# A transformer block on eight cores: memsets moved from GpSimd to VectorE and ScalarE, and a table load moved

## The chip, the cores and the metric

The kernel runs on the eight cores of one Trainium2 chip, the same program on each. The cores share no data: each computes its own 512 of the 4096 tokens. The metric is the device time of the slowest core in microseconds (us), the median of three runs.

## The reference

x has four sequences of 1024 tokens and 128 channels. What is computed, cut to what matters:

```python
xn = layernorm(layernorm(x)) * ln_g + ln_b          # two norms, one behind the other
q, k, v = xn @ Wq + bq, xn @ Wk + bk, xn @ Wv + bv  # 16 heads of 8 channels
x = x + softmax(q k^T / sqrt(8)) v                  # over the 1024 keys of the sequence
u = layernorm(x)
h_s = sum of 2 shared experts, each gelu(rmsnorm(u) @ W1 + b1) @ W2 + b2      # hidden 512
h_r = the 2 best of 8 routed experts, weighed by sigmoid(u @ centroids) / sum
x = x + u + h_s + h_r
```

## The kernel before

A core gets the whole sequence (1024 tokens, its own 512 first) and answers for its own. Five engines run instruction lists of their own, in the order of the code, and wait for one another by semaphores; the order is written out by hand. Tensors in SBUF have 128 partitions.

The work has three stages. **The prologue** (to about 28 us) norms x (two halves of four tiles of 128 tokens), turns it to channels by tokens (`xnT`), projects q, k and v, and splits q and k into three bfloat16 parts each (`q_parts`, `k_parts`) whose products add up to a float32 product. The parts must then be stacked: a pair of heads gets a tile of 128 partitions in `qs` and `ks`, with six products of 8 channels for each head and, in between, rows of zeros in `qs` and of ones in `ks`. Three of the eight pairs (`BUILT`) are stacked by TensorE with a matrix of zeros and ones, `pick`, which GpSimd fills: it clears `pick` and copies pieces of the identity into it (line 484). The other five pairs go through DRAM: SP, SyncE's queue, stores the parts and loads them into `qs` and `ks` in the new order (lines 424 to 436), on top of what GpSimd's memsets have put there. **The attention** (to about 125 us) takes 64 steps: TensorE computes scores into PSUM, VectorE takes their maxima (line 826), TensorE computes shifted scores, ScalarE the exponentials (line 693), TensorE the weighing with `vst`, which holds v, a column of ones for the sum and zeros. **The experts** follow.

Norming one half of x goes, on VectorE: statistics (line 740), aggregation (747), variance plus epsilon (753); the root on ScalarE (608); reciprocal and shift on VectorE (758, 762); then one pass per tile, `xn` = x times scale plus shift, three of four tiles on VectorE (768), one on ScalarE (614). TensorE then turns the four tiles (1099) and VectorE applies the affine weights (775, from PSUM). TensorE projects q, the first half of k (1105) and v (1111). Then comes the second half of x in the same way. Parts: ScalarE writes part 0 (626), VectorE the remainder (797), ScalarE part 1 (631), VectorE part 2 (803). ScalarE and TensorE then build the first three pairs (650, 1136).

GpSimd's list in the prologue, all at the top of its code: the identities (466 to 470), `zeros` (472), `pick` (475, 484), `acc` (487), in which the experts are summed, `before` (488, 490), a triangle for the routing, then memsets of `qs` (495), `ks` (496), `mparts` (497) and `vst` (498, 499). None of the last ones waits for anything. Later it splits each maximum into parts (`split_max`, 529 to 532) and splits expert weights (`split_w`). VectorE's first instruction is the memset of `cold` (732); with that tile TensorE multiplies to keep its clock up (1088). ScalarE loads the table of the square root with a small use of it (602), and that of the exponential behind the sixth of the nine builds (655).

```python
G.memset(qs[:, BUILT:, :].bitcast(F32), 0.0).then_inc(ones_set, 1)        # L495
G.memset(ks[:, BUILT:, :].bitcast(F32), TWO_ONES).then_inc(ones_set, 1)   # L496
```

Of the kernel before, what the change touches and what calls it, by code (L numbers as in the profile page):

```python
# [20 lines left out]
F32 = mybir.dt.float32  # L21
# [3 lines left out]
ALU = mybir.AluOpType  # L25
# [6 lines left out]
H, DH = 16, 8  # L32
# [52 lines left out]

BUILD_BEHIND = (0, 1, 2, 3, 4, 5)

DVE_TILES = (3, 2)
# [88 lines left out]
def held(ins, sem, count):  # L177

    if count > 0:
        ins._wait_ge(sem, count)  # L180
    return ins


def transformer_block(nc, x, consts, picks, w1, w2, out):
    with ExitStack() as ctx:
# [10 lines left out]
        def sem(name):  # L196
            return ctx.enter_context(nc.semaphore(name))
# [102 lines left out]
        ident_ready = sem("ident_ready")  # L300
        ones_set = sem("ones_set")
        cold_set = sem("cold_set")
# [90 lines left out]

        W_EARLY = 4
        W_OF_UNIT = {0: 2, 1: 3, 2: 3, 3: 3, **{u: 4 for u in (*range(4, 11), 14)}, 15: 7}
        ROUTED = [n for n, (e, _, _) in enumerate(FFN[:DIRECT]) if e >= E_SHARED]

        @block.sync
        def _(sp):
# [28 lines left out]

            sp.wait_ge(ones_set, 2)
            sp.wait_ge(q_out, 16 * PARTS)  # L430
# [33 lines left out]
        def _(pool):  # L464
# [9 lines left out]

            G.memset(pick[:, :, :, :, :].bitcast(F32), 0.0).then_inc(pick_zeroed, 1)
            pool.wait_ge(pick_zeroed, 1)
            pool.wait_ge(ident_ready, 2)
            for side, places in enumerate((Q_AT, K_AT)):
                for part, at in enumerate(places):
                    for p in range(BUILT):  # L480
# [5 lines left out]

            G.memset(acc[:, :], 0.0).then_inc(acc_cleared, 1)
            G.memset(before[:], 1.0).then_inc(before_set, 1)
            pool.wait_ge(before_set, 1)
            G.affine_select(out=before[:], in_=before[:], compare_op=ALU.is_gt, fill=0.0, base=0,  # L490
                            pattern=[[1, E_ROUTED], [-1, E_ROUTED]], channel_multiplier=0
                            ).then_inc(before_ready, 1)


            G.memset(qs[:, BUILT:, :].bitcast(F32), 0.0).then_inc(ones_set, 1)  # L495
            G.memset(ks[:, BUILT:, :].bitcast(F32), TWO_ONES).then_inc(ones_set, 1)  # L496
            G.memset(mparts[:, :, :, :].bitcast(F32), 0.0).then_inc(mparts_zeroed, 1)
            G.memset(vst[:, :, :, DH + 1:], 0.0)
            G.memset(vst[:, :, :, DH:DH + 1], 1.0).then_inc(vst_padded, 1)

# [67 lines left out]
            for u in range(UNITS):  # L568
                split_max(u)
                for i in ROOTS_OF_UNIT.get(u, ()):  # L570
                    root_step(i)
                for n in range(weights, weights + W_OF_UNIT.get(u, 0)):
                    split_w(n)
                weights += W_OF_UNIT.get(u, 0)

# [21 lines left out]
        def _(act):  # L597
# [3 lines left out]
            act.wait_ge(zeros_set, 1)  # L601
            A(loaded[:, 0:1], zeros[:, 0:1], ACT.Sqrt)

            def ln_roots(i):
# [23 lines left out]
            def part1(n):  # L628
                act.wait_ge(rest_done, n + 1)
                dst = q_parts[:, 1, :] if n == 0 else k_parts[:, 1, (n - 1) * HALF:n * HALF]  # L630
                nc.scalar.copy(dst, rest[:, n, :]).then_inc(part1_done, 1)
# [5 lines left out]
            part1(0)  # L637
            part1(1)
            part0(2)
            part1(2)  # L640
# [11 lines left out]
            for n in range(BUILT * BUILDS):  # L652
                keep_build(n)
                if n == 2 * BUILDS - 1:
                    A(loaded[:, 1:2], zeros[:, 0:1], ACT.Exp)

# [72 lines left out]
        def _(dve):  # L729
            V = nc.vector  # L730

            V.memset(cold[:], 0.0).then_inc(cold_set, 1)


# [242 lines left out]

            dve.wait_ge(vst_padded, 1)
            for s in range(STEPS * UNITS):
# [103 lines left out]
        def _(pe):  # L1083
# [109 lines left out]
            def weigh(m, c):  # L1193
# [3 lines left out]
                if c == 0:  # L1197
                    if m == 0:
                        pe.wait_ge(v_ready, 2)

                    after(pe, o_copied, m)
# [209 lines left out]
```

## Time and profile before

| what | us |
|---|---|
| median of three runs | 190.92 |
| lowest, highest | 190.67, 196.07 |
| the profiled execution | 188.91 |
| its span on the slowest core (core 7), first to last instruction | 187.0 |
| its spans on the other cores | 180.5 to 186.8 |
| busy in the span: TensorE, VectorE, ScalarE, GpSimd | 168.6, 154.2, 140.7, 91.6 |

All rows of the trace are from the profiled execution. Times of rows count from the start of the core's own span. What lies around the span is 188.91 - 187.0 = 1.9 us. PE is TensorE, DVE VectorE, ACT ScalarE, POOL GpSimd.

### The profile page before, as it was taken

The page shows a single profiled execution, that of the slowest core. Times are in us where ns is not written, and L with a number is a line of the kernel's source. Part 1 is how long each engine was busy: PE and PEld are TensorE (multiplying, and loading weights), DVE is VectorE, ACT ScalarE, POOL GpSimd, SP SyncE. Part 2 cuts the span into 40 slices and gives each one's busy share as a digit, 9 for nine tenths or more (in the row PEclk, how much of TensorE's full clock was granted, in tenths as well). Part 3 has the DMA queues.
Part 4 walks back from the last instruction along what each step waited for, and adds up shares of the span by engine and source line. Part 5 has one row for each costly group of instructions (what it writes and reads, how often), then busy time and mean ns, then how long its engine had stood idle before and what let it go on. Part 6 is the DMA issues. An engine that isn't in the chain of part 4 may idle for free.

```text
span 187.0 us, 4319 instructions; the slowest of 8 cores (180.5 to 187.0 us)
## 1 busy us (share of the span) xinstructions
PE 168.6 (90%) x1479; PEld 97.1 (52%) x1479; DVE 154.2 (82%) x287; ACT 140.7 (75%) x308; POOL 91.6 (49%) x193
## 2 busy tenths in 40 slices
PE   6408889999999999999999998999999999999991
PEld 2104442233333333334333344679999888889980
DVE  1696649999999999998999952849997996598993
ACT  3100657699999999996979989799967899877850
POOL 7990000468778888888044688311143410045430
PEclk9955999999999999999999999999999999999999
DMA  4880047133699000000000000007000000700001
GB/s 106 226 289 4 2 124 191 57 100 103 168 266 306 3 4 0 0 4 2 4 0 5 0 0 5 0 5 210 14 4 0 2 0 5 221 5 0 4 28 32
DMA packets 8958, 11.67 MB, mean 62 GB/s; under 512 B 712, under 2 KB 5288, under 8 KB 8936
## 3 DMA queue, kind: packets, MB, share of 16 engines
q1 hardware_dynamic: 8936, 11.39, 21.3%
q8 instruction: 12, 0.20, 0.4%
q14 instruction: 10, 0.08, 0.1%
HBM read 9.63 MB, written 1.75 MB: 61 GB/s over the span
## 4 chain that ended last, share of the span: by engine, by line
PE 60%; DVE 16%; issue 10%; ACT 9%; DMA 2%; POOL 1%; POOLq 0%; DVEq 0%; ACTq 0%
PE bank L1206 16%; PE bank L1186 9%; DVE halfmax L826 6%; PE slot L1158 5%; ACT probs L693 5%; PE slot L1265 4%; PE bank L1320 4%; PE slot L1273 4%; PE slot L1272 4%; PE bank L1323 3%; PE bank L1322 3%; DMA x_res<-x 2%; DVE hid_low L1003 2%; PE slot L1105 2%; PE bank L1218 1%
## 5 line engine op out<-in xcount | busy, mean ns | idle before, releaser
L826 DVE TENSOR_REDUCE halfmax<-slot 128x2 f32<-128x1024 f32 x64 | 75.0, 1218 | 2.8 <-PE slot L1158 2.5
L693 ACT ACTIVATE probs<-bank 128x512 f32<-128x512 f32 x128 | 69.7, 599 | 8.4 <-PE bank L1186 4.7
L1003 DVE TENSOR_TENSOR hid_low<-hid,hid_high 128x256 fp32r<-128x256 f32 (+1 forms) x68 | 37.0, 568 | 8.7 <-ACT hid_high L717 8.0
L1206 PE MATMUL bank<-probs,vst 128*32 128x256 f32 x512 | 39.4, 389 | 1.1 <-ACT o_sb L667 1.0
L712 ACT ACTIVATE hid<-slot,given 128x256 f32<-128x256 f32 (+1 forms) x68 | 32.0, 513 | 6.1 <-PE slot L1273 6.0
L1186 PE MATMUL bank<-qs,ks 64*128 64x256 bf16 x256 | 27.4, 275 | 0.7 <-ACT probs L693 0.4
L1158 PE MATMUL slot<-ks,qs 64*128 64x512 bf16 x128 | 25.5, 379 | 1.0 <-DVE halfmax L826 0.9
L582 POOL TENSOR_TENSOR acc<-acc,gated 128x256 f32<-128x256 f32 (+1 forms) x11 | 11.0, 1004 | 28.4 <-DVE gated L1027 28.4
L717 ACT CAST hid_high<-hid 128x256 fp32r<-128x256 f32 (+1 forms) x55 | 23.3, 459 | 0.0
L1186 PEld LDWEIGHTS bank<-qs,ks 64*128 64x128 bf16 x256 | 8.6, 94 | 26.8 <-ACT probs L693 19.0
L1320 PE MATMUL bank<-hid_high,w_high 128*128 128x256 f32 (+1 forms) x68 | 21.2, 312 | 0.5 <-DVE hid_low L1003 0.5
L1265 PE MATMUL slot<-rT_high,w_high 128*128 128x256 f32 (+1 forms) x68 | 21.1, 311 | 0.0
L1323 PE MATMUL bank<-hid_high,w_low 128*128 128x256 f32 (+1 forms) x68 | 20.5, 302 | 0.0
L1273 PE MATMUL slot<-rT_high,w_low 128*128 128x256 f32 (+1 forms) x68 | 20.5, 302 | 0.0
L1322 PE MATMUL bank<-hid_low,w_high 128*128 128x256 f32 (+1 forms) x68 | 20.5, 301 | 0.0
L1272 PE MATMUL slot<-rT_low,w_high 128*128 128x256 f32 (+1 forms) x68 | 20.4, 301 | 0.0
L1206 PEld LDWEIGHTS bank<-probs,vst 128*32 128x32 f32 x512 | 10.9, 108 | 16.8 <-ACT probs L693 9.0
L529 POOL TENSOR_TENSOR mparts<-negmax,zeros 128x4 bf16<-128x4 f32 x16 | 3.4, 212 | 32.4 <-DVE negmax L831 32.4
L588 POOL TENSOR_SCALAR hid_high<-hid 128x256 fp32r<-128x256 f32 x13 | 6.6, 509 | 16.1 <-ACT hid L712 16.0
L1320 PEld LDWEIGHTS bank<-hid_high,w_high 128*128 128x128 f32 x68 | 12.8, 189 | 1.7 <-DVE hid_low L1003 1.2
L1265 PEld LDWEIGHTS slot<-rT_high,w_high 128*128 128x128 f32 x68 | 12.9, 189 | 1.5 <-ACT hid L712 0.7
L520 POOL TENSOR_TENSOR w_low<-w_raw,w_high 128x512 fp32r<-128x512 f32 x10 | 12.7, 1272 | 1.2
(167 smaller groups left out, 259.3 us busy)
## 6 DMA issues: line engine op xcount, KB each, us to landing
w_raw<-w SPq DMA_DIRECT2D x20, 256.0 KB, 6.9
gate_in<-gates_scr SPq DMA_DIRECT2D x2, 640.0 KB, 6.0
ks<-k_scr SPq DMA_DIRECT2D x10, 96.0 KB
gate_in<-gates_scr SPq DMA_DIRECT2D x2, 384.0 KB, 5.7
x_res<-x SPq DMA_DIRECT2D x2, 256.0 KB, 4.6
k_scr<-k_parts SPq DMA_DIRECT2D x1, 480.0 KB, 3.6
qs<-q_scr SPq DMA_DIRECT2D x10, 48.0 KB
k_scr<-k_parts SPq DMA_DIRECT2D x1, 320.0 KB, 4.2
```

The costliest lines, as they stand in the source:

```text
L693: held(A(probs[:, u % PROBS_RING, 2 * d + a, :], exp_bank(m), ACT.Exp, scale=SCALE), s2_full, m + 1).then_inc(exp_done, 1)
L712: held(A(hid[:, n % 2, k, 0:size], up_ps[k][:, 0:size], ACT.Gelu, bias=column("b1", e * HCH + k)), up_full, HCH * n + k + 1).then_inc(gelu ...
L826: held(V.tensor_reduce(halfmax[:, u % 2, :, tile, half], max_slot[max_item(s) % SLOTS][:, :, :], AX.X, ALU.max), s1_full, 2 * (s + 1)).the ...
L1003: ins = V.tensor_tensor(hid_low[:, n % 2, k, 0:size], hid[:, n % 2, k, 0:size], hid_high[:, n % 2, k, 0:size].bitcast(F32), ALU.subtract)
L1158: ins = mm(max_slot[max_item(s) % SLOTS][:, a, :], qs[rows, p, at:at + P], ks[rows, p, half * HALF:(half + 1) * HALF], start=True, stop=True)
L1186: ins = mm(exp_bank(m)[:, i * QUERIES:(i + 1) * QUERIES], ks[rows, p, c * P:(c + 1) * P], qs[rows, p, g * QUERIES:(g + 1) * QUERIES], star ...
L1206: last = mm(o_ps[VCOLS * h:VCOLS * (h + 1), 0:QUERIES], vst[:, c, head, :], probs[:, u % PROBS_RING, c // 2 * 2 + a, at], start=(c == 0), ...
L1265: ins = mm(up_ps[k][:, 0:size], high, rT_high[:, cs], start=True, stop=False)
L1272: mm(up_ps[k][:, 0:size], high, rT_low[:, cs], start=False, stop=False)
L1273: mm(up_ps[k][:, 0:size], low, rT_high[:, cs], start=False, stop=True).then_inc(up_full, 1)
L1320: held(mm(result, high, hid_high[:, n % 2, k, 0:size], start=(k == 0), stop=False), low_done, HCH * n + k + 1)
L1322: mm(result, high, hid_low[:, n % 2, k, 0:size], start=False, stop=False)
```

## The change

`pick` is cleared by VectorE (1152 words of 4 bytes for each partition), and so are the three pairs 3 to 5 of `ks` (1536 words filled), both right behind `cold`. GpSimd clears `qs` where `pick` was, and waits with pairs 6 and 7 of `ks`, with `mparts` and with the column of ones of `vst` until the last part of the keys is ready. The zeros of `vst` are copied by ScalarE from `zeros`, behind its first table load. `acc` and `before` move into the attention, behind the split of unit 11 (of 16). The table of the exponential is loaded ahead of part 0 of the keys' second half. The wait for `vst` goes from VectorE's first maximum to TensorE's first weighing, and SP waits for `qs_zeroed` and both fills of `ks` instead of `ones_set`.

```diff
+FILLED = 6
+        CLEAR_AT = 11
 # SP
-            sp.wait_ge(ones_set, 2)
+            sp.wait_ge(qs_zeroed, 1)
+            sp.wait_ge(ks_filled, 2)
 # GpSimd
-            G.memset(pick[:, :, :, :, :].bitcast(F32), 0.0).then_inc(pick_zeroed, 1)
+            G.memset(qs[:, BUILT:, :].bitcast(F32), 0.0).then_inc(qs_zeroed, 1)
...
-            G.memset(acc[:, :], 0.0).then_inc(acc_cleared, 1)
-            G.memset(before[:], 1.0).then_inc(before_set, 1)
-            pool.wait_ge(before_set, 1)
-            G.affine_select(out=before[:], in_=before[:], compare_op=ALU.is_gt, fill=0.0, base=0,
...
-            G.memset(qs[:, BUILT:, :].bitcast(F32), 0.0).then_inc(ones_set, 1)
-            G.memset(ks[:, BUILT:, :].bitcast(F32), TWO_ONES).then_inc(ones_set, 1)
+            pool.wait_ge(parts_ready, 3)
+            G.memset(ks[:, FILLED:, :].bitcast(F32), TWO_ONES).then_inc(ks_filled, 1)
             G.memset(mparts[:, :, :, :].bitcast(F32), 0.0).then_inc(mparts_zeroed, 1)
-            G.memset(vst[:, :, :, DH + 1:], 0.0)
             G.memset(vst[:, :, :, DH:DH + 1], 1.0).then_inc(vst_padded, 1)
+            def clear_later():
+                G.memset(acc[:, :], 0.0).then_inc(acc_cleared, 1)
+                G.memset(before[:], 1.0).then_inc(before_set, 1)
+                held(G.affine_select(out=before[:], in_=before[:], compare_op=ALU.is_gt, fill=0.0, base=0,
...
                 split_max(u)
+                if u == CLEAR_AT:
+                    clear_later()
 # ScalarE
             A(loaded[:, 0:1], zeros[:, 0:1], ACT.Sqrt)
+            pads = vst[:, :, :, DH + 1:].rearrange("p t h c -> p (t h) c")
+            nc.scalar.copy(pads, zeros[:, 0:1].unsqueeze(2).to_broadcast(list(pads.shape))).then_inc(vst_padded, 1)
...
             part1(1)
+            A(loaded[:, 1:2], zeros[:, 0:1], ACT.Exp)
             part0(2)
...
                 keep_build(n)
-                if n == 2 * BUILDS - 1:
-                    A(loaded[:, 1:2], zeros[:, 0:1], ACT.Exp)
 # VectorE
             V.memset(cold[:], 0.0).then_inc(cold_set, 1)
+            V.memset(pick[:, :, :, :, :].bitcast(F32), 0.0).then_inc(pick_zeroed, 1)
+            V.memset(ks[:, BUILT:FILLED, :].bitcast(F32), TWO_ONES).then_inc(ks_filled, 1)
...
-            dve.wait_ge(vst_padded, 1)
 # TensorE, before the first weighing
+                        pe.wait_ge(vst_padded, 2)
```

GpSimd's list in the prologue, from the identities to the first split of a maximum. Before:

```order
L470 AFFINE_SELECT identb<-identb 128x128
L472 MEMSET zeros 128x8
L475 MEMSET pick 128x1152
...
L484 TENSOR_SCALAR pick<-identb 128x2x8 x3
L487 MEMSET acc 128x512
L488 MEMSET before 128x64
L490 AFFINE_SELECT before<-before 128x64 [waits before_set]
L495 MEMSET qs 128x1280
L496 MEMSET ks 128x2560
L497 MEMSET mparts 128x256
L498 MEMSET vst 128x128x23
L499 MEMSET vst 128x128
```

And after:

```order
L475 AFFINE_SELECT identb<-identb 128x128
L477 MEMSET zeros 128x8
L480 MEMSET qs 128x1280
...
L489 TENSOR_SCALAR pick<-identb 128x2x8 x3
L494 MEMSET ks 128x1024 [waits parts_ready]
L495 MEMSET mparts 128x256
L496 MEMSET vst 128x128
```

Behind the copies into `pick` stand three memsets that wait for the parts, instead of eight instructions that wait for nothing outside GpSimd.

VectorE's list from its start to the three passes over x. Before:

```order
L732 MEMSET cold 128x512
L740 BN_STATS stats<-x_res 128x6 [waits x_in0]
L740 BN_STATS stats<-x_res 128x6 x3
L747 BN_AGGR moments<-stats 128x2 [waits bn_done]
L747 BN_AGGR moments<-stats 128x2 x3
L753 TENSOR_SCALAR small<-moments 128x4 [waits aggr_done]
```

And after:

```order
L740 MEMSET cold 128x512
L742 MEMSET pick 128x1152
L743 MEMSET ks 128x1536
L751 BN_STATS stats<-x_res 128x6 [waits x_in0]
L751 BN_STATS stats<-x_res 128x6 x3
L758 BN_AGGR moments<-stats 128x2 [waits bn_done]
```

Two memsets now stand ahead of the first statistics.

ScalarE's list between part 1 of the queries and the first build, after the change (before, line 602's use of the root is followed at once by the root at 608, and the exponential stands at 655 behind the sixth build):

```order
L609 ACTIVATE loaded<-zeros 128x1 [waits zeros_set]
L611 COPY vst<-zeros 128x128x23
L617 ACTIVATE small<-small 128x4 [waits ln_var]
...
L640 CAST k_parts<-rest 128x512 [waits rest_done]
L648 ACTIVATE loaded<-zeros 128x1
L635 ACTIVATE k_parts<-bank,given 128x512 [waits qk_full]
L640 CAST k_parts<-rest 128x512 [waits rest_done]
L658 CAST qs<-bank 128x512 [waits build_full]
```

The copy into `vst` stands ahead of the root, and the table load of the exponential ahead of part 0 of the keys' second half.

## Rows read from the trace of the kernel before

**Rows 1.** The cores: span and mean granted clock of TensorE (1 is 2.4 GHz).
```profile
core 0: 181.8 us, clock 0.987
core 1: 184.0 us, clock 0.979
...
core 7: 187.0 us, clock 0.972
```
**Rows 2.** Chain of waits, core 7, 0 to 34 us: start us, us, what.
```profile
8.33 0.05 DVE xn L768
8.38 5.58 issue
```
**Rows 3.** VectorE's timeline, core 7: start us, us, instruction, count, idle before.
```profile
1.24 0.48 DVE L732 MEMSET cold<- 128x512 bf16 x1 [1.24 <-PEq L1363]
5.33 0.87 DVE L740 BATCH_NORM_STATS2 stats<-x_res 128x6 f32<-128x128 f32 x4 [3.61 <-DMA x_res<-x]
...
8.07 6.22 DVE L768 TENSOR_SCALAR xn<-x_res,small 128x128 f32<-128x128 f32 x3
...
21.66 0.80 DVE L775 TENSOR_SCALAR xnT<-slot,given 128x512 f32<-128x512 f32 x1
...
28.19 1.23 DVE L826 TENSOR_REDUCE halfmax<-slot 128x2 f32<-128x1024 f32 x1 [1.34 <-PE slot L1158]
```
**Rows 4.** GpSimd's timeline, core 7.
```profile
3.41 3.22 POOL L484 TENSOR_SCALAR pick<-identb 128x48 bf16<-128x48 bf16 x18 [0.23 <-POOL pick L475]
...
13.59 0.31 POOL L499 MEMSET vst<- 128x128 f32 x1
```
**Rows 5.** VectorE's timeline, core 0.
```profile
10.03 1.10 DVE L753 TENSOR_SCALAR small<-moments 128x4 f32<-128x4 f32 x1
...
22.95 1.23 DVE L826 TENSOR_REDUCE halfmax<-slot 128x2 f32<-128x1024 f32 x1 [1.79 <-PE slot L1158]
```
**Rows 6.** GpSimd's timeline, core 0.
```profile
8.88 2.23 POOL L496 MEMSET ks<- 128x2560 f32 x1
```
**Rows 7.** VectorE's timeline, core 1.
```profile
23.57 1.23 DVE L826 TENSOR_REDUCE halfmax<-slot 128x2 f32<-128x1024 f32 x1 [1.34 <-PE slot L1158]
```
**Rows 8.** TensorE's timeline, core 7.
```profile
14.54 1.09 PE L1099 MATMUL slot<-ident,xn 128*128 128x128 f32 x4 [7.60 <-DVE xn L768]
...
16.70 3.29 PE L1105 MATMUL slot<-xnT,given 128*128 128x512 f32 x4 [0.21 <-DVE xnT L775]
```
**Rows 9.** TensorE's timeline, core 1.
```profile
9.18 1.08 PE L1099 MATMUL slot<-ident,xn 128*128 128x128 f32 x4 [2.28 <-DVE xn L768]
...
11.33 2.52 PE L1105 MATMUL slot<-xnT,given 128*128 128x512 f32 x4 [0.21 <-DVE xnT L775]
```
**Rows 10.** Windows, core 7: busy (instructions) by engine, granted clock, DMA share, GB/s.
```profile
14.00:18.00 4.00, 3.24 (x8) 1.82 (x9) 2.68 (x14) 0.21 (x1) 0.00 (x0) 0.50 0.01 4
```
**Rows 11.** TensorE's timeline, core 0.
```profile
8.09 0.63 PE L1099 MATMUL slot<-ident,xn 128*128 128x128 f32 x4 [0.92 <-DVE xn L768]
...
9.79 1.96 PE L1105 MATMUL slot<-xnT,given 128*128 128x512 f32 x4 [0.64 <-DVE xnT L775]
```
**Rows 12.** ScalarE's timeline, core 7.
```profile
3.56 0.20 ACT L602 ACTIVATE loaded<-zeros 128x1 f32<-128x1 f32 x1
7.20 0.21 ACT L608 ACTIVATE small<-small 128x4 f32<-128x4 f32 x1 [3.43 <-DVE small L753]
...
18.84 0.69 ACT L626 ACTIVATE q_parts<-slot,given 128x512 bf16<-128x512 f32 x1 [1.43 <-PE slot L1105]
...
23.80 0.69 ACT L626 ACTIVATE k_parts<-bank,given 128x512 bf16<-128x512 f32 x1 [1.35 <-PE bank L1105]
...
31.83 1.28 ACT L655 ACT_TABLE_LOAD   x1
```
**Rows 13.** Groups by line and shape, ScalarE, core 7: busy us, mean ns of one.
```profile
L717 ACT CAST hid_high<-hid 128x512 fp32r<-128x512 f32 x12 | 7.1, 618 | 0.0
...
L614 ACT ACTIVATE xn<-x_res,small 128x128 f32<-128x128 f32 x3 | 1.4, 487 | 0.7 <-DVE small L762 0.7
```

More of the change, by code:

```diff
@@ L300, in transformer_block @@
         ident_ready = sem("ident_ready")
-        ones_set = sem("ones_set")
+        qs_zeroed = sem("qs_zeroed")
+        ks_filled = sem("ks_filled")
         cold_set = sem("cold_set")
@@ L485, in _ @@
             last.then_inc(pick_ready, 1)
-            G.memset(acc[:, :], 0.0).then_inc(acc_cleared, 1)
-            G.memset(before[:], 1.0).then_inc(before_set, 1)
-            pool.wait_ge(before_set, 1)
-            G.affine_select(out=before[:], in_=before[:], compare_op=ALU.is_gt, fill=0.0, base=0,
-                            pattern=[[1, E_ROUTED], [-1, E_ROUTED]], channel_multiplier=0
-                            ).then_inc(before_ready, 1)
-            G.memset(qs[:, BUILT:, :].bitcast(F32), 0.0).then_inc(ones_set, 1)
-            G.memset(ks[:, BUILT:, :].bitcast(F32), TWO_ONES).then_inc(ones_set, 1)
+            pool.wait_ge(parts_ready, 3)
+            G.memset(ks[:, FILLED:, :].bitcast(F32), TWO_ONES).then_inc(ks_filled, 1)
             G.memset(mparts[:, :, :, :].bitcast(F32), 0.0).then_inc(mparts_zeroed, 1)
-            G.memset(vst[:, :, :, DH + 1:], 0.0)
             G.memset(vst[:, :, :, DH:DH + 1], 1.0).then_inc(vst_padded, 1)
+            def clear_later():
+                G.memset(acc[:, :], 0.0).then_inc(acc_cleared, 1)
+                G.memset(before[:], 1.0).then_inc(before_set, 1)
+                held(G.affine_select(out=before[:], in_=before[:], compare_op=ALU.is_gt, fill=0.0, base=0,
+                                     pattern=[[1, E_ROUTED], [-1, E_ROUTED]], channel_multiplier=0), before_set, 1
+                     ).then_inc(before_ready, 1)
             def split_w(n):
```

## The prediction

> **What bounds the kernel now.** I read the spans of the cores first, since the time is that of the slowest: core 7 has 187.0 us, core 0 181.8, core 1 184.0 [rows 1]. All run the same program, so 5 us are lost somewhere by some cores only. The chain of waits of core 7 names the place: between two passes of VectorE's layer norm over x stand 5.58 us of "issue", time in which it waited for nothing that the profile shows [rows 2]. In VectorE's timeline the three passes at line 768 take 6.22 us together [rows 3]. The second began 0.26 behind the first (8.07, 8.33), so all three should take 0.9.
>
> What held them? GpSimd's timeline fills exactly that time: its last memset ends at 13.90 (13.59 + 0.31) [rows 4], and VectorE goes on at 13.96. Core 0 shows the same in small: a pass over four values at line 753 takes 1.10, though such small passes take about 0.2, from 10.03 to 11.13 [rows 5], and GpSimd's memset of `ks` ends at 11.11 [rows 6]. So a tensor_scalar of VectorE from SBUF to SBUF waits for the running memset to end, and back-to-back memsets can hold it for several. Other work is not held: the maxima, and the pass over PSUM.
>
> The Trainium skill states this as a rule (SBUF — State Buffer, "Who interferes with whom"): one port pair is shared by VectorE and GpSimd, an exclusive lock for a whole instruction, and VectorE takes it only in its two-port modes or with two SBUF inputs. Both stalls agree. By that rule neither the fills that VectorE takes over nor the maxima beside GpSimd's late fills are held, which makes two terms below exactly 0 for which the rows alone leave a bound of 1.5 each.
>
> Does the stall reach the end? Core 7's first maximum starts at 28.19, core 0's at 22.95 [rows 3, 5]. To the end of the span remain 158.8 us on both (187.0 - 28.2, 181.8 - 22.95). What is late at the first maximum is late at the end, one for one. Core 1 has 160.4 left (184.0 - 23.57) [rows 1, 7]; its mean clock is lower than core 0's, 0.979 against 0.987, so some cores have a tail longer by 1.6, whatever the start.
>
> **The change, part by part.**
> *Memsets off GpSimd.* It keeps `qs` (1280 words, 1.1 us at the 0.87 ns per word of 2560 in 2.23 [rows 6]), behind `zeros`, where `pick` was. The copies into `pick` then begin at 3.4 as before and end at 6.6 [rows 4]. After that GpSimd is silent until the last part of the keys. Nothing lies over 8.07 to 13.96, and the stall goes: the third pass starts at 8.59, 0.26 behind the second, not at 13.96, so 5.37 is saved. PE's transposes start at 14.54 - 5.37 = 9.17 [rows 8].
>
> *What is late next: the projections.* PE will then have stood idle from 6.94 (14.54 - 7.60) to 9.17, 2.23 us. In core 1 it stood 2.28 idle, and its four transposes, also at 9.18, took 1.08 [rows 9]. That is the time at the lower clock level: core 7's took 1.09 with 0.50 granted, 1.2 GHz [rows 8, 10]; core 0's, after 0.92 idle, took 0.63 [rows 11]. So I let core 7 follow core 1: transposes to projections 2.15 us, start at 11.32. From there to the second `xnT` pass core 7 needs 4.96 (16.70 to 21.66 [rows 3, 8]), of which 0.77 may go since core 1's projections take 2.52, not 3.29. I take 4.7: 16.0. Then 6.53 to the first maximum (21.66 to 28.19), 22.55. Bounds: at worst 22.8; at the upper clock all the way 1.70 (8.09 to 9.79) + 1.1 (half of 1.96, and a handover) + 2.82 (18.84 to 21.66 [rows 3, 12]) give 14.8 and 21.3.
>
> *VectorE's two memsets* (1152 and 1536 words) begin behind `cold`, at 1.72, and x arrives at 5.33 [rows 3]. `cold` is 512 elements of 2 bytes, 256 words, in 0.48: 0.95 ns per element or 1.9 per word. At 0.95 both end at 4.3; at GpSimd's rate plus their fixed parts at 4.4; at 1.9 at 6.8, 1.5 too late. I take 0, nearest to GpSimd's like fill of words; the bound of 1.5 stays in the range. `cold` ran beside GpSimd's memsets in its usual 0.48, so I expect no lock.
>
> The Trainium skill (VectorE: DVE Perf Modes, "Zero memsets can be issued as uint32") gives one cycle per element whatever the type; an estimate by it is 2688 / 0.96 GHz = 2.8 us, ending at 4.6, and no row shows a fill of this size on VectorE. By it core 7 pays nothing, and cores whose x comes near 4.4 some tenths.
>
> *ScalarE's copy of zeros into `vst`* (2944 elements) starts at 3.76 and must be over by 7.20, when the root is wanted [rows 12]. An SBUF pass of 512 elements takes 618 ns [rows 13], one of a single element 0.20 [rows 12], so 0.81 ns per element: 2.6 us, ending near 6.4. Hidden, 0.8 to spare. Upper bound: 487 ns for 128 elements [rows 13], 3.8 per element, 11.2 us.
>
> *Exponential's table* takes 1.28 and its first use 0.20 at most [rows 12]. It now stands where ScalarE idled 1.35 before the third part: 0 to 0.13, on the chain; I take 0.1. The gap at its old place is worth nothing: the builds it delayed lie behind maxima that VectorE does without a pause.
>
> *GpSimd's late work.* `ks` (1024 words, 0.9), `mparts` and one column of `vst`, 0.3 each, stand behind the last part of the keys: 1.5 us, done long before the first maxima are complete, 5 us after the first one starts. The loads of the stacked keys also wait for the stores of the parts, which end later than this `ks`. Cost 0, bound 0 to 1.5. `acc` and `before` (1.0 us) go behind unit 11's split, with no weights queued between it and unit 12; only a few small VectorE passes could meet them: 0 to 0.3, taken as 0.
>
> *Sum on core 7:* 28.19 - 22.55 - 0.1 = 5.5 saved, ending at 181.5. Core 1, with its tail of 160.4, would end at 183.0 if it were as late as core 7, and at 181.7 by the faster way. So on the profiled execution, 188.91 with 1.9 around its span of 187.0, I expect 183.9 (182.0 + 1.9; 183.4 to 184.9). Its median neighbours are higher, 190.92. I read that as a stalled core that also has the long tail: 28.2 + 160.4 + 1.9 = 190.5. The same sum afterwards is 22.65 + 160.4 + 1.9 = 184.9. With the 0.4 that was missing before it would be 185.3; that the late start and the long tail now need not meet takes some away. I forecast 185.0, 5.9 below the median.
>
> **Rivals.**
> *VectorE's fills are late* (1.9 ns per word). For it: `cold` may be filled by words. Against: GpSimd fills a word in 0.87. It gives 185.0 + 1.5 = 186.5.
> *The clock, or a wait on GpSimd's late fills, eats part.* PE stays at the lower level for the later projections, or the first split waits. The first costs about what the early projections lost, 3.29 - 1.96 = 1.3; the second up to 1.5. 186.4.
> *All goes at the upper clock.* For it: core 0 kept that clock behind a gap of 0.92. Against: core 1 lost it behind 2.28, and core 7's gap will be 2.23. First maximum at 21.3 instead of 22.55: 183.7.
> *The stall is not the memsets'.* x and the weights are loaded in the same time, and their transfers end near 14 too. Against it: the end at 11.13 in core 0 falls on a memset's end and the transfers go on. Then nothing is saved: 190.9.
> *Slower: ScalarE's copy holds the root.* At 3.8 ns per element it ends at 3.76 + 11.2 = 15.0, the root runs 7.8 later, and less 5.5 saved the kernel is 2.3 slower: 193.2. It decides from 12.7 on, 3.0 ns per element. Against it stand all large passes of ScalarE.
>
> **How the numbers follow.** The forecast (184 to 186) has 0.63, late fills 0.07, clock or late GpSimd 0.13, upper clock 0.09, no stall removed 0.05, ScalarE's copy 0.03. The threshold of 2%, about what a measurement can tell, is 187.1. Forecast, clock, upper clock and most of the late fills are under it: 0.88. The slow copy beyond 194.7 has 0.02, the rest within is 0.10. The range runs from the upper clock with the short tail, 183.0, to late fills with a second loss, 187.6.
>
> **What would show it.** The three passes at the old line 768 take 0.9 on every core; GpSimd is silent from 6.7 until the keys' last part; the first maximum starts near 22.6 on core 7 and 20.5 to 21.5 on the others; spans within 3 us of each other; VectorE's two fills end before 4.7 and ScalarE's copy before 6.6; part 2's first pass comes 1.4 after ScalarE's last cast. I am wrong if a pass is stalled with no memset beside it, if fills or copy reach past 5.3 or 7.2, or if the time from the first maximum to the end is no longer 158.8 to 160.4.

## The result and the profile after

The kernel after takes 196.41 us (median of four runs, 196.36 to 196.63), the kernel before 190.79 on the same chip: a ratio of 1.033 [1.021, 1.045], slower where 185.0 was forecast. The profiled execution took 196.63. Unlike almost all executions of the kernel before, each of these four had some cores whose TensorE was granted 0.81 of its full clock for most of the span. Called "cut" below, this is the subject of what follows. The pairs of neighbouring cores that were cut changed from run to run: 2, 3, 4 and 5; 2 and 3; 0, 1, 6 and 7; all but 4 and 5. Ratios in this document compare only executions near the fastest of their kernel and with neither half of the chip slower than the other, which leaves out most of the kernel before's on some chips, so that a ratio can differ from that of the medians by up to 1.7% (the latter is 1.029 here).

The cores of the profiled execution (as [rows 1]):

```profile
core: us from the first to the last instruction, mean granted TensorE clock
core 0: 179.7 us, clock 0.996
core 1: 181.4 us, clock 0.987
core 2: 194.2 us, clock 0.838
core 3: 194.9 us, clock 0.836
core 4: 194.4 us, clock 0.838
core 5: 194.4 us, clock 0.838
core 6: 179.8 us, clock 0.999
core 7: 180.3 us, clock 0.994
```

There are two kinds of cores and nothing between. Core 7 went from 187.0 to 180.3; the four with the low clock need 14 more than their neighbours (194.5 against 180.3, means of four cores).

VectorE's timeline on core 7 (as [rows 3]):

```profile
1.92 1.02 DVE L742 MEMSET pick<- 128x1152 f32 x1 [0.19 <-issue]
...
3.21 1.34 DVE L743 MEMSET ks<- 128x1536 f32 x1 [0.27 <-issue]
...
4.87 0.87 DVE L751 BATCH_NORM_STATS2 stats<-x_res 128x6 f32<-128x128 f32 x4 [0.33 <-DMA x_res<-x]
...
7.47 0.86 DVE L779 TENSOR_SCALAR xn<-x_res,small 128x128 f32<-128x128 f32 x3
...
20.85 1.23 DVE L837 TENSOR_REDUCE halfmax<-slot 128x2 f32<-128x1024 f32 x1 [1.34 <-PE slot L1168]
```

ScalarE's and then GpSimd's on core 7 (as [rows 12], [rows 4]):

```profile
3.69 2.63 ACT L611 COPY vst<-zeros 128x2944 f32<-128x2944 f32 x1
6.60 0.20 ACT L617 ACTIVATE small<-small 128x4 f32<-128x4 f32 x1 [0.29 <-DVE small L764]
...
15.08 1.28 ACT L648 ACT_TABLE_LOAD   x1
16.37 0.20 ACT L648 ACTIVATE loaded<-zeros 128x1 f32<-128x1 f32 x1
16.48 0.67 ACT L635 ACTIVATE k_parts<-bank,given 128x512 bf16<-128x512 f32 x1
```
```profile
3.27 3.22 POOL L489 TENSOR_SCALAR pick<-identb 128x48 bf16<-128x48 bf16 x18
...
19.63 0.95 POOL L494 MEMSET ks<- 128x1024 f32 x1 [13.14 <-DVE k_parts L814]
```

TensorE's (as [rows 8]):

```profile
6.09 1.68 PE L1098 MATMUL bank<-cold 128*128 128x512 bf16 x4
8.58 0.63 PE L1109 MATMUL slot<-ident,xn 128*128 128x128 f32 x4 [0.81 <-DVE xn L779]
...
10.28 1.95 PE L1115 MATMUL slot<-xnT,given 128*128 128x512 f32 x4 [0.64 <-DVE xnT L786]
```

So the prologue did what the change says. The three passes take 0.86 instead of 6.22, the fills end ahead of x, and GpSimd is silent for 13.14. The first maximum starts 7.34 earlier (28.19 to 20.85) and 159.45 remain, as forecast. On core 3, one of the four, it is hardly later, and 173.85 remain (194.9 - 21.05):

```profile
21.05 1.23 DVE L837 TENSOR_REDUCE halfmax<-slot 128x2 f32<-128x1024 f32 x1 [1.53 <-PE slot L1168]
```

The windows of core 2 show when the clock changes, and under them stand two of core 6, which was not cut (columns as [rows 10]):

```profile
8.00:12.00 4.00, 3.18 (x13) 1.78 (x14) 3.04 (x15) 1.13 (x3) 0.00 (x0) 1.00 0.99 307
...
13.40:13.80 0.40, 0.33 (x2) 0.00 (x0) 0.40 (x1) 0.20 (x1) 0.00 (x0) 1.00 0.29 108
13.80:14.20 0.40, 0.00 (x0) 0.00 (x0) 0.40 (x2) 0.15 (x1) 0.00 (x0) 0.92 0.08 31
14.20:14.60 0.40, 0.00 (x0) 0.00 (x0) 0.40 (x2) 0.40 (x1) 0.00 (x0) 0.81 0.08 20
...
160.00:172.00 12.00, 12.00 (x51) 10.11 (x50) 6.96 (x11) 8.98 (x17) 1.54 (x1) 0.81 0.35 89
172.00:173.00 1.00, 1.00 (x9) 0.95 (x8) 0.65 (x2) 1.00 (x4) 0.31 (x1) 0.87 0.00 0
173.00:180.00 7.00, 7.00 (x51) 6.52 (x50) 5.99 (x10) 4.78 (x15) 2.91 (x4) 1.00 0.00 0
```
```profile
14.20:14.60 0.40, 0.00 (x0) 0.00 (x0) 0.40 (x2) 0.40 (x1) 0.00 (x0) 1.00 0.14 46
...
20.00:40.00 20.00, 19.56 (x146) 6.12 (x147) 19.41 (x22) 14.93 (x28) 10.24 (x23) 1.00 0.39 115
```

At 8 to 12 us, all over the chip, TensorE works at the full clock beside transfers of 276 to 307 GB/s. The clock falls to 0.81 at 14 us, after TensorE's second transposes, and returns at 172.5, while TensorE works on as before. Were TensorE the bound all that time, 158 us at 0.81 would cost 158 x 0.19 = 30 us. The 14 measured are about half of that. VectorE's maxima are not cut (1.23 for one on core 3 as on core 7); that they and ScalarE's work set the rest of the pace is argued, not shown.

### The profile page after: what moved, and what is told of

It reads as the page before. It is cut to its first block, busy times and chain, and to the rows that moved or that the text cites. A ratio compares the mean times of both kernels' runs of the same rounds, so it can differ in the third digit from the quotient of the medians.

```text
span 194.9 us, 4321 instructions; the slowest of 8 cores (179.7 to 194.9 us)
## 1 busy us (share of the span) xinstructions
PE 183.9 (94%) x1479; PEld 102.9 (53%) x1479; DVE 153.6 (79%) x289; ACT 144.1 (74%) x309; POOL 86.3 (44%) x191
## 4 chain that ended last, share of the span: by engine, by line
PE 88%; DVE 4%; ACT 2%; issue 2%; DMA 2%; POOLq 0%; DVEq 0%; ACTq 0%
PE bank L1217 22%; PE bank L1196 12%; PE slot L1168 9%; PE slot L1276 5%; PE slot L1284 5%; PE slot L1283 5%; PE bank L1333 5%; PE bank L1331 5%; PE bank L1334 5%; PE bank L1146 4%; PE bank L1098 2%; PE bank L1229 2%; DMA x_res<-x 2%; PE slot L1245 1%; ACT probs L701 1%
## 5 line engine op out<-in xcount | busy, mean ns | idle before, releaser
L837 DVE TENSOR_REDUCE halfmax<-slot 128x2 f32<-128x1024 f32 x64 | 77.5, 1222 | 7.7 <-PE slot L1168 6.3
L1217 PE MATMUL bank<-probs,vst 128*32 128x256 f32 x512 | 46.3, 449 | 0.1
L1168 PE MATMUL slot<-ks,qs 64*128 64x512 bf16 x128 | 28.1, 433 | 0.0
L1276 PE MATMUL slot<-rT_high,w_high 128*128 128x256 f32 (+1 forms) x68 | 22.4, 329 | 0.0
L1284 PE MATMUL slot<-rT_high,w_low 128*128 128x256 f32 (+1 forms) x68 | 21.9, 322 | 0.0
L1283 PE MATMUL slot<-rT_low,w_high 128*128 128x256 f32 (+1 forms) x68 | 21.9, 321 | 0.0
L1276 PEld LDWEIGHTS slot<-rT_high,w_high 128*128 128x128 f32 x68 | 14.4, 212 | 1.3 <-ACT hid L720 0.5
L1284 PEld LDWEIGHTS slot<-rT_high,w_low 128*128 128x128 f32 x68 | 14.4, 212 | 0.5
L1331 PEld LDWEIGHTS bank<-hid_high,w_high 128*128 128x128 f32 x68 | 14.2, 209 | 1.0 <-DVE hid_low L1013 0.4
L1283 PEld LDWEIGHTS slot<-rT_low,w_high 128*128 128x128 f32 x68 | 14.4, 212 | 0.5
```

The lines of the kernel that those rows point to most:

```text
L837: held(V.tensor_reduce(halfmax[:, u % 2, :, tile, half], max_slot[max_item(s) % SLOTS][:, :, :], AX.X, ALU.max), s1_full, 2 * (s + 1)).the ...
L1168: ins = mm(max_slot[max_item(s) % SLOTS][:, a, :], qs[rows, p, at:at + P], ks[rows, p, half * HALF:(half + 1) * HALF], start=True, stop=True)
L1217: last = mm(o_ps[VCOLS * h:VCOLS * (h + 1), 0:QUERIES], vst[:, c, head, :], probs[:, u % PROBS_RING, c // 2 * 2 + a, at], start=(c == 0), ...
L1276: ins = mm(up_ps[k][:, 0:size], high, rT_high[:, cs], start=True, stop=False)
L1283: mm(up_ps[k][:, 0:size], high, rT_low[:, cs], start=False, stop=False)
L1284: mm(up_ps[k][:, 0:size], low, rT_high[:, cs], start=False, stop=True).then_inc(up_full, 1)
```

## The experiments

Each kernel below is the kernel after with the edit shown. The expectations name their theories. At the start there were three. "Together": all cores now reach the attention within 0.6 us of each other, where before they were up to 6.5 us apart (first maxima at 21.72 on core 2, at 28.19 on core 7), and that brings the cut. "Pause": TensorE's idle time and its stretch at the lower clock ahead of the dense work had kept each core by itself from being cut. "Another part": the fills, the copy or the table load bring it. "Projections" (second group) puts it down to the float32 projections at the full clock on both cores of a pair, beside the weights' transfers. "Load" (third group) puts it down to TensorE's work on real numbers, at the full clock on many cores at once in the first 14 us. "x of y" always means: x of y executions in which some core had the cut. Unless said otherwise the kernels of one group ran on one chip, beside the kernel before.

### First group: the stall and the pause come back

**a_stall_back** gives GpSimd its old back-to-back memsets again, behind the copies into `pick`.

```diff
+            for place, lo, words in ((one, 0, 512), ..., (two, 2944, 128)):   # 8, the old sizes
+                G.memset(place[:, lo:lo + words], 0.0).then_inc(filled, 1)
+            pool.wait_ge(filled, 8)
```

> The changed kernel, with GpSimd's old row of memsets put back behind its copies into pick, onto memory that is free then (8 memsets, 7808 words), so that only the stall of VectorE returns; fills on VectorE, the copy on ScalarE and the table load stay where the change put them. Theory 'together': the eight cores now reach the dense matmuls within 0.4 us of each other, and the chip answers with a clock of 0.81 on some pairs of cores; with the stall back the cores are spread again, first maxima over 20 to 28 us, few or no cores under 0.9, and 189 to 191 us. Theory 'pause' (each core alone: the stretch at the lower clock ahead of the dense work was what kept a core from being cut): the same 189 to 191, but any core without a long stall is cut. Rival 'another part' (the fills, the copy or the table load bring the cut): still cores at 0.84 and 196 us.

190.31 us, ratio 1.013 [1.005, 1.021], 0 of 4 cut. The memsets of GpSimd, and the first maximum of core 7:

```profile
6.41 7.01 POOL L497 MEMSET w_high<- 128x512 f32 x8
```
```profile
27.65 1.23 DVE L844 TENSOR_REDUCE halfmax<-slot 128x2 f32<-128x1024 f32 x1 [1.34 <-PE slot L1175]
```

The memsets alone bring the loss of 6.8 us back (20.85 to 27.65 here; 27.2 to 28.8 over all eight cores). No execution was cut. But the kernel after itself did not run on this chip, and the nearest to it, e_none below, was cut in only 1 of 4, so 0 of 4 does not show that the stall kept the cut away.

**b_hold_all** makes the same delay in another way, by 6144 words cleared on VectorE.

```diff
             ln_shifts(0)
+            V.memset(w1_high[:, 0:HOLD, :].bitcast(F32), 0.0)          # HOLD = 6
+            V.memset(w2_high[:, 0:HOLD, :, :].bitcast(F32), 0.0)
             ln_apply(0)
```

> The changed kernel, with 6144 words of memset on VectorE (some 5.4 us) ahead of its first pass over x, on every core alike: the pause of TensorE and its stretch at the lower clock are as in core 7 before, but no core is earlier than another. 'Together': cores are still cut to 0.84, the first maximum starts at 26 to 27, and the time is 200 to 203 us. 'Pause': no core under 0.95, 186 to 189 us (26.5 + 159 to 160.4 + 1.9).

190.52 us, ratio 1.013 [1.004, 1.022], 0 of 4. All first maxima lie between 27.6 and 28.5: the cores are within 0.9 us of each other, almost as close as in the kernel after, and are not cut. On this chip that decides as little as a_stall_back. That cores start together is not enough by itself, as the kernel after shows further down: its first maxima lie within 0.4 us of each other on two chips (20.46 to 20.77), and there it was cut in 0 of 10. The same kernel on another chip, as **b_hold_third**:

> The changed kernel with VectorE held for some 5.4 us on every core, in the same session. If this chip cuts the changed kernel and the cut needs projections at the full clock: none of these executions is cut, 190 to 191 us. If it needs only cores that start together: cut as often as the changed kernel, 202 us. If the chip cuts neither, nothing is told apart.

189.67 us, 0 of 6, on a chip where the kernel after was not cut either (after_third below).

**e_one_of_pair** reads a number for each core and holds cores 1, 3, 5 and 7 only; **e_none** does the same with the number 0 everywhere.

```diff
+            turns = nc.values_load(late[0:1, 0:1], ...)
...
+            with nc.If(turns > 0):
+                V.memset(w1_high[:, 0:HOLD, :].bitcast(F32), 0.0)
+                V.memset(w2_high[:, 0:HOLD, :, :].bitcast(F32), 0.0)
```

> The same kernel, with the number 1 on cores 1, 3, 5 and 7: these hold VectorE for 5.4 us ahead of the first pass over x, the others do not. 'Together' within a pair of neighbouring cores, or over the chip: no core is cut, first maxima 5 to 6 us apart, 190 to 194 us by the late cores. 'Pause': the four early cores are cut as in the control, the late ones not, 198 to 201 us. If only the number of cores of a die that start together counts (two of four here), also no cut.

> Control of the next run: VectorE reads a number of its core from memory behind its first memset and skips two memsets if it is 0; it is 0 on all eight. 22 warm-up matmuls instead of 14 cover the reading, which delays all cores alike by some 2 to 4 us. All theories: as the changed kernel, later by that, cores at 0.84, 198 to 201 us.

e_one_of_pair: 191.17 us, ratio 1.018 [1.010, 1.027], 0 of 4. Early and late cores end as far apart as they start (first maxima at 21.95 on core 0, 29.52 on core 1), so cores do not wait for one another:

```profile
core 0: 181.0 us, clock 1.000
core 1: 188.8 us, clock 0.981
```

e_none: 185.62 us, ratio 0.986 [0.973, 0.998], and 1 of 4, cores 6 and 7 at 0.84, 197.03 us. Holding half of the cores may have kept the cut away; with 0 of 4 against 1 of 4 nothing is decided. What e_none tells is that the kernel after is faster than before where no core is cut, even with 1 to 2.5 us spent on reading the number (first maxima at 21.7 to 23.3).

### Second group: the change by itself on another chip

**after_again** is the kernel after, **c_exp_back** has the exponential's table at its old place, **f_warm_4** has 4 multiplications by zeros at the start, not 14, and **d_weights_late** issues the first eight weight loads behind the store of the q parts.

```diff
 # c_exp_back
-            A(loaded[:, 1:2], zeros[:, 0:1], ACT.Exp)
...
+                if n == 2 * BUILDS - 1:
+                    A(loaded[:, 1:2], zeros[:, 0:1], ACT.Exp)
 # f_warm_4
-WARM_FIRST, ... = 14, 2, 2, 2, 2
+WARM_FIRST, ... = 4, 2, 2, 2, 2
 # d_weights_late
-            for e in range(W_EARLY):
-                load_weights(e)
...
             store(q_scr, q_parts, Q_AT, q_out)
+            for e in range(W_EARLY):
+                load_weights(e)
```

> The changed kernel again, since the last four kernels ran on a chip of their own session. If the cut belongs to the kernel: 3 or 4 of 4 runs with at least one pair of cores at 0.84, 196 us. If it belonged to the chip of the first measurement: no core under 0.97 in most runs, 183 to 185 us.

183.38 us against 189.25, ratio 0.975 [0.961, 0.988], 0 of 4. All eight spans lie between 179.6 and 182.0. Without a cut the change saves 5.9 us.

> The changed kernel with exponential's table loaded at its old place, behind the sixth build. Under every theory in which TensorE's early dense work brings the cut: as the changed kernel, cores at 0.84, 196 us (on uncut cores the first maximum 0.1 earlier). Only if the load itself matters: fewer cuts.

183.27 us, 0.976 [0.966, 0.985], 0 of 4. The table's move is worth nothing.

> The changed kernel with 4 warm-up matmuls at the start instead of 14, so that TensorE is idle from about 4 us and does the first transposes and projections at the lower clock level, on all cores, aligned. New theory 'projections' (the cut comes when both cores of a pair do the float32 projections at the full clock at the same moment, while the weights arrive; both runs with TensorE's pause had none of it): no core cut, first maximum about 1.3 later than in the changed kernel, 184 to 186 us. If only alignment or the early start of the attention counted: cores at 0.84 and 196.

184.9 us, 0.984 [0.961, 1.007], 1 of 4 (cores 4 to 7 at 0.82 to 0.85, 199.81 us). After 4.45 us of idling, TensorE's transposes and projections take as long as in [rows 8] or longer, on core 1:

```profile
8.19 1.09 PE L1109 MATMUL slot<-ident,xn 128*128 128x128 f32 x4 [4.45 <-DVE xn L779]
...
10.34 3.75 PE L1115 MATMUL slot<-xnT,given 128*128 128x512 f32 x4 [0.22 <-DVE xnT L786]
```

In [rows 10] such durations stand beside a granted clock of 0.50; the windows of this trace give 1.00 from 0 to 16 us, so here only the durations speak for the lower level. That costs 1.5 us (184.9 against 183.4), and it does not exclude a cut, as "projections" had it.

> The changed kernel with the first eight loads of expert weights (2 MB) issued behind the store of the queries' parts, not at the start, so that no large transfer runs beside the projections. If transfers beside dense matmuls bring the cut: no core at 0.84, 183 to 186 us. If TensorE alone does: as the changed kernel, 196 us, or fewer cuts if x arrives at more different times.

189.24 us, the same as the median of the kernel before (189.25; ratio 1.017 [1.012, 1.023]), 0 of 10. It tells little of the cut, as the kernel after had none there either, and it loses 6 us elsewhere. SyncE's queue on core 3, in this kernel and then in after_again (start us, us, instruction, count):

```profile
21.43 2.34 SPq L423 DMA_DIRECT2D k_scr<-k_parts  x3
31.28 1.64 SPq L440 DMA_DIRECT2D qs<-q_scr  x2
```
```profile
19.20 2.37 SPq L426 DMA_DIRECT2D k_scr<-k_parts  x3
24.85 1.64 SPq L441 DMA_DIRECT2D qs<-q_scr  x2
```

The first maxima are unchanged (20.5), but the stores of the keys' parts go out 2.2 later and land later still, behind 2 MB of weights, so the stacked loads start 6.4 later. TensorE then waits for them:

```profile
37.48 0.61 PE L1167 MATMUL slot<-ks,qs 64*128 64x512 bf16 x2 [3.12 <-DMA ks<-k_scr]
```

### How often: two more chips

**after_third** and **after_fourth** are the kernel after.

> The changed kernel a third time, in a session of its own, for the cut took 4 of 4 executions in the first session and 0 of 4 in the second. Theory 'lottery by chip': the kernel's own time is 183 to 184 us, and whether pairs of cores are cut to 0.81 depends on the chip or its state; here either nearly all or nearly none of the executions are cut. Theory 'lottery by execution': about half of them.

183.32 us (183.22 to 183.55) against 189.0, 0 of 6.

> The changed kernel once more, on whichever chip comes. So far cut in 4 of 4, 0 of 4 and 0 of 6 executions. Either nearly all of these executions are cut (196) or nearly none (183.4); a mixture would speak against a property of the chip.

183.22, 184.89, 196.46 and 196.83 us, 2 of 4: once cores 0 to 5, once 4 and 5. With the first four runs the kernel after had 6 of 18, and on the same four chips the kernel before 3 of 42. The kernel before had 4 of 60, on all chips together (counting as cut the one of 196.07 us, whose cores are not on record). In two of these four some cores have a mean clock of 0.89 to 0.94, between the two kinds above; no profile of them exists. Uncut the kernel after saves 5.7 to 5.9 us by the medians of two chips, and 5.7 and 4.0 in the two uncut executions here; cut it loses 5.6 to 7.9.

### Third group: what brings the cut

On the chip of after_fourth, **g_real_load** puts two float32 products of `xn` behind each set of transposes, where two small products of zeros were. Nothing uses them.

```diff
+                for _ in range(2):
+                    mm(misc[:, :], xn[:, 4 * i, :], xn[:, 4 * i:4 * i + 4, :]..., start=True, stop=True)
```

> The changed kernel, but behind each set of four transposes TensorE does two float32 matmuls of 128x512 over the normed x where it did two bfloat16 matmuls over zeros, so that it works on real numbers through the two short pauses of the projections, on all cores at once. Theory 'load' (the cut answers to TensorE's work on real numbers on several cores in the first 14 us): more cuts than the changed kernel beside it on the same chip. If the cut has nothing to do with TensorE's load there: as the changed kernel, later by 1 to 2 us, 184 to 186 where no core is cut.

197.24 us, ratio 1.046 [1.040, 1.053], 4 of 4, and each time all eight cores. Later, on the same chip, as **g_real_again** beside three variants:

> The same two float32 products of xn behind each set of transposes as in the kernel that was cut on all cores in 4 of 4 runs; now as the measure for its three variants. Theory 'load' (TensorE's work on real numbers at the full clock on all cores in the first 14 us brings the cut): cut again on most or all cores, 196.8 to 197.8 us. If the cut hangs on the chip more than on the kernel, it is missing here: about 184.5 us (183.4 plus about 1.2 for the products' place in the prologue).

197.10 us, 1.057 [1.049, 1.065], 5 of 5, four to eight cores each time. **g_zero_load** multiplies the tile of zeros instead, with the same number of columns:

```diff
-                for _ in range(2):
-                    mm(misc[:, :], xn[:, 4 * i, :], xn[:, 4 * i:4 * i + 4, :]..., ...)
+                for _ in range(4):
+                    mm(misc[:, 0:256], cold[:, 0:256].bitcast(F32), cold[:, :].bitcast(F32), ...)
```

> The two float32 products of xn are replaced by four float32 products of the tile of zeros, with the same number of columns in all and the same place; nothing in the result hangs on either. If the numbers that are multiplied decide (load as current), zeros bring no more than the kernel after has by itself: no cut, or cuts in some runs only, and about 184.5 us in the others. If TensorE's being busy decides, whatever it multiplies: cut on all cores as with xn, 197 us.

183.60 us (183.45 to 183.74), 0.985 [0.979, 0.990], 0 of 4. **g_hold** is g_real_load with the two memsets of b_hold_all:

> Two float32 products of xn as before, and 6144 words cleared on VectorE ahead of the first pass over x, so that TensorE pauses ahead of the first transposes as in the kernel before. If the pause and the lower clock ahead of the projections are what keeps the cut away (0 of 14 runs with them so far): no cut, first maxima at 28 to 29.5 us, about 191 us. If the load of real numbers decides whether or not TensorE had paused: cut on most cores, about 190.5 + 14 = 204 to 205 us.

191.90 us, 1.029 [1.023, 1.036], 0 of 4, with first maxima at 28.4 to 29.9. **g_weights_late** is g_real_load with the move of d_weights_late:

> Two float32 products of xn as before, and the first eight weight loads behind the store of the q parts, as in the kernel with late weights that was never cut (0 of 10). If the transfers beside TensorE's first work share in bringing the cut: no cut, 189 to 191 us. If TensorE's load is enough: cut as with the products alone, on most cores, 202 to 205 us (189.2 plus 14).

189.27 us, 1.013 [1.005, 1.021], 0 of 5. The windows of core 1 in g_real_load, g_zero_load, g_weights_late and g_hold:

```profile
8.00:12.00 4.00, 3.81 (x12) 1.94 (x13) 2.65 (x14) 0.70 (x2) 0.00 (x0) 1.00 0.98 305
12.00:13.00 1.00, 1.00 (x9) 0.86 (x7) 0.97 (x3) 1.00 (x4) 0.00 (x0) 1.00 0.97 311
13.00:14.00 1.00, 1.00 (x7) 0.80 (x6) 0.42 (x2) 1.00 (x2) 0.00 (x0) 0.84 0.61 232
```
```profile
8.00:12.00 4.00, 3.81 (x16) 2.79 (x17) 2.92 (x14) 0.70 (x2) 0.00 (x0) 1.00 1.00 308
12.00:13.00 1.00, 1.00 (x9) 0.86 (x7) 0.69 (x1) 1.00 (x4) 0.00 (x0) 1.00 0.93 322
```
```profile
8.00:12.00 4.00, 3.82 (x12) 2.02 (x13) 2.92 (x14) 0.72 (x2) 0.00 (x0) 1.00 0.00 0
12.00:13.00 1.00, 1.00 (x9) 0.86 (x7) 0.71 (x1) 1.00 (x4) 0.00 (x0) 1.00 0.00 0
```
```profile
12.00:13.00 1.00, 0.00 (x0) 0.00 (x0) 1.00 (x1) 0.00 (x0) 0.00 (x0) 0.50 0.81 299
...
14.00:16.00 2.00, 1.78 (x6) 1.29 (x7) 1.33 (x5) 0.00 (x0) 0.00 (x0) 0.50 0.01 2
```

TensorE is as busy with zeros as with `xn` (3.81 of 4 us), beside like transfers (308 and 305 GB/s), and nothing is cut. So it is the numbers, not the busy time. With `xn` but no transfers beside it (0 GB/s), there is no cut either, on this chip. In g_hold TensorE pauses and comes back at 0.50 when the transfers have ended, so pause and missing transfers are not told apart there. On this chip 9 of 9 stand against three times nothing (0 of 13).

**g_weights_behind** and **h_weights_behind** issue all weight loads behind the loads of the stacks, the first with the two products and the second without, and move GpSimd's first splits of weights from unit 0 to unit 1.

```diff
-        W_EARLY = 4
+        W_EARLY = 0
-        W_OF_UNIT = {0: 2, 1: 3, 2: 3, 3: 3, **{u: 4 for u in (*range(4, 11), 14)}, 15: 7}
+        W_OF_UNIT = {1: 2, 2: 4, 3: 4, **{u: 4 for u in (*range(4, 11), 14)}, 11: 1, 15: 7}
```

> The two float32 products of xn behind each set of transposes, and all weight loads of the experts behind the loads of the stacked q and k, none ahead; GpSimd's first steps of splitting weights move by one to two units to fit. The stacks are no longer held up, so TensorE should not pause at 20 to 40 us as it did with late weights. Theory 'products and transfers together': no transfers beside TensorE's work at 8 to 14 us, so no cut, and about 183.6 to 185 us. Rival, that the late weights kept the cut away through the held-up stacks (a pause, a lower clock behind 20 us): cut again, about 197 us.

> The kernel after, with all weight loads behind the loads of the stacks, and nothing else (no added products). If the transfers beside the first products are needed for the cut: never cut, and as fast as the kernel after is where it is not cut, 182.5 to 184.5 us, ratio 0.965 to 0.98. If GpSimd's later splits of the weights end too late for the experts or hold up the parts of the maxima: 1 to 4 us more. If the transfers do not matter: some runs at 196 to 197 us, as 2 of 4 of the kernel after on a chip that cut it.

They took 198.1 and 197.31 us, neither as expected. SyncE needs 1.42 for each two of the 20 loads of stacks, so the first weights go out at 39.84, and GpSimd stands in front of them, with the split of the maxima queued behind it (h_weights_behind, core 7):

```profile
39.84 0.53 SPq L407 DMA_DIRECT2D w_raw<-w  x1
```
```profile
45.52 0.69 POOL L517 TENSOR_SCALAR w_high<-w_raw,given 128x512 fp32r<-128x512 f32 x1 [13.77 <-DMA w_raw<-w]
```
```profile
48.26 0.37 PE L1229 MATMUL bank<-qs,identb 128*128 128x256 bf16 x1 [11.36 <-POOL mparts L537]
```

TensorE's wait for that split, 11.36 us, is most of the 14 us by which this kernel lies above the uncut kernel after (183.3), and it was my edit's. Yet 2 of 6 and 1 of 6 were cut as well (cores 6 and 7 at 0.83 twice; cores 4 to 7 at 0.80 to 0.83 once), on the chip of the first group; those executions took 9 to 13 us more than the others. No weights moved beside the first products in either kernel (0 GB/s at 8 to 14 us). The profiled executions were not among the cut ones, so where the cut began there is not known; if it was at 14 us again, transfers make it likelier but are not needed for it.

## Why the prediction was wrong

- *The stall* (5.37 us on core 7, for back-to-back memsets of GpSimd): right. The three passes took 0.86 us without them, and the stall came back with them (a_stall_back).
- *Fills on VectorE, copy on ScalarE, late fills, table* (0, 0, 0 and 0.1): right. The fills took 0.87 to 0.89 ns per word, the copy 2.63 us (2.6 was worked out), the table's move nothing (c_exp_back).
- *"So I let core 7 follow core 1"*: mis-sized. TensorE's gap ahead of the transposes was 0.81, not 2.23. Its products of zeros go on to 7.77 (6.09 + 1.68), not to 6.94 as in [rows 8], and the transposes start at 8.58, since x lands 0.46 earlier than in [rows 3]. So it kept the upper clock and the first maximum came at 20.85, not 22.65. The rival "all goes at the upper clock" (21.3, and 183.7 for the whole) describes the executions without a cut, whose medians on two chips are 183.3 and 183.4.
- *"To the end of the span remain 158.8 us on both", "a tail longer by 1.6, whatever the start"*: this is the step that failed. It was read from cores that all had a clock of 0.97 or more, and I took their agreement for a constant of the kernel. It holds for uncut cores, also with the first maximum at 28 (159.4 in b_hold_all, from 27.99 to 187.4), and becomes 173.9 on core 3, more than 13 us above the longest tail in the sum and over twice what the sum saved. On the fourth chip TensorE's clock beyond 14 us hung on what TensorE did ahead of it (g_real_load and g_real_again against g_zero_load).
- *The rivals* had one way to end slower, by ScalarE's copy. None let a faster prologue change the clock of what follows. One row pointed there: the times before reach from 190.67 to 196.07, a step of 5.4 us, and no term of the sum explained it.

The Trainium skill (TensorE: Matmul & The Clock Gate, "Seeing it yourself") describes a limiter that takes a whole die to 13/16 of the clock once three of its cores multiply densely, and that zeros do not trip. The level agrees (0.81), and so does the part on zeros (g_zero_load). The extent does not: here pairs of cores are cut, sometimes one pair of a die, and all eight multiply densely in every execution, while 56 of 60 of the kernel before have no cut. By that rule as it stands both kernels would always be cut, and the change would save at the start what it saves without a cut.

Shown: the cut is what made the kernel slower. On the fourth chip, more products of real numbers in the first 14 us brought it in 9 of 9 executions, the same products of zeros in 0 of 4, and the same products with no transfers beside them in 0 of 5; on the chip of the first group the products without such transfers were cut in 2 of 6 (g_weights_behind), so the part of the transfers is not settled. Argued only: that the change brings the cut by the same way, by having all eight cores project at the full clock beside the weights' transfers. Before, only cores 0, 2 and 4 did so; cores 3, 6 and 7 stood idle beside the transfers and projected at 0.50 behind them, as in [rows 10]. For it speaks that with the pause put back none of 18 was cut (a_stall_back, b_hold_all and b_hold_third, g_hold), though only the four of g_hold stand on a chip that was known to cut the kernel without the pause. Against it stands f_warm_4, whose projections were as slow as before and which was cut in 1 of 4. Open: whether cores that start together are needed, why pairs, why one chip cut 4 of 4, another 2 of 4 and two others 0 of 10, and what ends it near 172.5. No version was found that keeps the gain and excludes the cut.

## What to carry to other kernels

A sum from the trace of before holds only at the clock that its rows had. When a change makes several cores multiply earlier, faster or beside more transfers, add a rival in which TensorE's clock is cut for what follows, and price it from rows at the lower clock; an odd slow run among the times of before is such a row. Measure such a change on more than one chip: here the same kernel is 3% faster or 3% slower by the chip it lands on, and on one chip by the execution. And a load that is moved behind others waits for their issue too, 0.7 us each on SyncE here, not only for their bytes.

## What was unexpected of the hardware

- The granted clock has a level of 0.81 that came between 12.7 and 14.3 us and stayed to 172 to 173.5 in the profiled executions of the kernel after, of g_real_load and of g_real_again, through TensorE's busy and idle times alike. It came for both cores of a neighbouring pair (0 and 1, 2 and 3, ...) in each of these and in every cut execution of the kernel after.
- On one chip it hung on the numbers multiplied: 9 of 9 executions with two more float32 products of `xn`, 0 of 4 with zeros at the same busy time.
- At 0.81, the weighing's products slow by less than the clock: those of line 1217, with 256 columns on the moving side, take 449 ns each on core 3 of the kernel after, 389 on core 7 of the same execution and on core 3 of after_again, a factor of 1.15 against 1/0.81 = 1.23 (groups by line, TensorE, core 3 of both kernels):

```profile
L1217 PE MATMUL bank<-probs,vst 128*32 128x256 f32 x512 | 46.3, 449 | 0.1
```
```profile
L1217 PE MATMUL bank<-probs,vst 128*32 128x256 f32 x512 | 39.4, 389 | 1.1 <-ACT o_sb L675 1.0
```
